# Gate logits in a bank of their own, routing ahead of the first row maxima, value projections by batch: one edit of an attention and mixture-of-experts block

## The chip, the cores and the metric

One Trainium2 chip; the program runs on one of its cores. The metric is the device time of one execution in microseconds (us), and the kernel before is given by the median of three runs. A profile is one further execution with the hardware profiler on. Engines are named as the profile names them: PE (TensorE), PEld (its weight loads), DVE (VectorE), ACT (ScalarE), POOL (GpSimd) and SP (SyncE, which here only issues DMAs).

## What is computed

x is 4 batches of 512 tokens of 128 features. It is normalised over its features, and two branches read the result: causal attention with 16 heads of 8 features, and a mixture of 16 experts in which each token goes to one expert with room for 160 tokens.

```
xn = layernorm(x)
q, k = split(xn @ qk_w + qk_b);  v = xn @ v_w
attn = softmax(causal(q k^T / sqrt(8)))
s = (resid_gain*attn + skip_gain*eye - centre_gain*uniform) v @ cproj_w
logits = xn @ gate_w.T;  expert = argmax(softmax(logits))
slot = running number of the token within its expert (dropped from 160 on)
h = relu(dispatched @ w1[e]);  y = h @ w2[e];  ans = prob * y back at the token
out = x + s * silu(ans)
```

## The kernel before, in words

Tokens lie in 16 tiles of 128, four to a batch. The program is five instruction streams, one per engine, tied by semaphores; nothing is reordered at run time. The order of each stream is written out by a small table. Attention is cut into 16 stages k (a batch and four of its heads), each of twelve steps; stage k holds the steps 12k to 12k+11, and two stages of lead-in run from step -24 to -1. In each step an engine does, in this order, its share of the second pass of stage k (`s2`: scores by key on PE L869, exponential on ACT L706, masks on POOL L584), of the first pass two stages ahead (`s1`: scores by query on PE L838, row maximum on DVE L1173 and L1177), and then of whatever the table has placed at that step with `place(kind, arg, step)`.

What the change and the prediction speak of:

- **Layer norm and transposes** (L1048 to L1072 on DVE, `turn_x` L760 on PE, `copy_xT` L650 on ACT). DVE normalises all 16 tiles; PE turns each batch into a PSUM bank of the pair `mi_bank` (uses of the pair alternate between its two banks, in the order of the list `uses`), and ACT copies it out.
- **Values and gate logits** (`project_v` L791, `copy_values` L687). One fp32 matmul per tile gives both: its right side `wvg` is v_w and the gate weights side by side, 144 columns. Three tiles share a bank, so there are six groups; the first runs right after the q and k projections, the others at steps -22 to -18.
- **Routing** on DVE: `choose_experts` (L1094, seven operations, step -17) turns logits into a one-hot choice, `count_ahead` (L810, PE, step -14) counts earlier tokens of the same expert, `number_slots` (L1123, step -14) makes the slot indices `idx`.
- **Scatter**: sixteen indirect DMAs issued by POOL (L544) write the token rows to `slot_rows`, one every second step from step -19. SP reads them back at step 18 (L487), PE turns them from step 26 (L929), and the experts follow from step 32, one every 5 steps (L941, L951). Their results are turned from step 116, SP stores them (L494), and POOL gathers them back with sixteen indirect DMAs from step 126 (L552), and weighs them from step 152 (L610).
- **Maxima of a stage** (`maxT`, one step into the stage before it): POOL splits the row maxima in three parts (L595 to L601), PE transposes them (L923), ACT copies them, SP places them with four DMAs (L463). PE's second pass of that stage needs them. PE waits at L923 for POOL, and everything behind L923 on PE waits too.
- **q and k of batch 1** (`qk`, L771, step 7): a projection on PE, two splits on ACT, one on DVE and one on POOL (L415), then six placing DMAs on SP (`place`, two steps later).

## Time and profile before

| | us |
|---|---|
| median of three runs | 283.27 |
| lowest, highest of them | 282.52, 287.43 |
| profiled execution, its own time | 285.11 |
| its span | 283.4 |
| busy: PE, DVE, ACT, POOL | 229.3, 178.3, 139.8, 126.4 |

The span is the stretch that the profile's clock covers; all stamps below are microseconds from its start. Busy PE time counts matmuls that overlap in the pipeline, and at the lower granted clock the same matmul counts longer. In the strip by slices one digit stands for 7.1 us.

### The profile page before, as it was taken

What the parts mean: (1) busy time and instruction counts of PE and PEld (TensorE: products, weight loads), DVE (VectorE), ACT (ScalarE), POOL (GpSimd) and SP (SyncE); (2) the same over time, 40 slices, a digit from 0 to 9 for tenths busy, and PEclk for the clock granted to TensorE, in tenths of its full rate; (3) what the DMA queues carried; (4) which work ended last, traced back from release to release, by engine and by line L of the source; (5) the groups of instructions that cost most, each with busy time, mean ns of one, the idle gap of its engine ahead of it and who ended that gap; (6) DMA issues with size and microseconds to landing.
All of it is one profiled execution on the core that took longest, in us unless ns stands there. A gap on an engine that the chain in (4) does not pass through costs nothing.

```text
span 283.4 us, 4759 instructions
## 1 busy us (share of the span) xinstructions
PE 229.3 (81%) x1631; PEld 111.1 (39%) x1631; DVE 178.3 (63%) x516; ACT 139.8 (49%) x276; POOL 126.4 (45%) x219
## 2 busy tenths in 40 slices
PE   5639642797889999999999999999825949698982
PEld 1326320222135555565556465645301304142441
DVE  6954762867486666676667666679922737770554
ACT  3521400155459584636475756463712535785640
POOL 6052437767967243134303340235077867513320
PEclk9965755559599999999999999999985869897999
DMA  6199301106460239423432393000611110000111
GB/s 186 40 207 285 103 12 47 49 20 164 96 180 2 77 82 239 129 76 88 136 80 76 109 226 116 0 4 1 189 27 31 37 38 20 2 25 16 40 37 37
DMA packets 29721, 23.58 MB, mean 83 GB/s; under 512 B 3057, under 2 KB 25986, under 8 KB 29698
## 3 DMA queue, kind: packets, MB, share of 16 engines
q1 hardware_dynamic: 28640, 21.20, 28.8%
q0 software_dynamic: 1024, 2.07, 2.6%
q8 instruction: 13, 0.21, 0.3%
q14 instruction: 10, 0.08, 0.1%
q10 hardware_dynamic: 34, 0.01, 0.0%
HBM read 12.09 MB, written 4.72 MB: 59 GB/s over the span
## 4 chain that ended last, share of the span: by engine, by line
PE 57%; POOL 15%; issue 10%; DVE 7%; DMA 5%; ACT 3%; SPq 1%; POOLq 0%; DVEq 0%; ACTq 0%
PE o_bank L896 11%; PE s_bank L869 11%; PE mi_bank L941 8%; PE mi_bank L951 7%; POOL xn L552 5%; POOL slot_rows L544 4%; PE s_bank L838 4%; POOL probs L584 3%; PE mi_bank L800 3%; PE mi_bank L771 2%; PE s_bank L847 2%; DMA result_rows<-slot_sb 2%; DMA stack<-parts 2%; PE mi_bank L906 2%; ACT probs L706 2%
## 5 line engine op out<-in xcount | busy, mean ns | idle before, releaser
L706 ACT ACTIVATE probs<-s_bank 128x512 f32<-128x512 f32 x160 | 91.0, 595 | 58.9 <-PE s_bank L869 58.8
L1173 DVE CUSTOM_DVE_ANT_0 s_bank<-s_bank,causal 128x512 f32<-128x512 f32 (+1 forms) x128 | 78.6, 642 | 61.5 <-PE s_bank L838 60.5
L584 POOL TENSOR_SCALAR_AFFINE_SELECT probs<-probs 128x512 f32<-128x512 f32 x64 | 40.4, 644 | 80.6 <-ACT probs L706 80.5
L838 PE MATMUL s_bank<-stack 64*128 64x512 bf16 (+3 forms) x256 | 69.4, 339 | 4.8 <-DMA stack<-parts 2.7
L869 PE MATMUL s_bank<-stack 64*128 64x384 bf16 (+3 forms) x256 | 59.7, 328 | 4.2 <-ACT probs L706 3.2
L896 PE MATMUL o_bank<-probs,v_aug 128*9 128x256 f32 (+3 forms) x512 | 48.4, 479 | 0.1
L1177 DVE TENSOR_REDUCE mx<-s_bank 128x2 f32<-128x512 f32 (+1 forms) x64 | 34.2, 553 | 4.4 <-PE s_bank L847 4.3
L869 PEld LDWEIGHTS s_bank<-stack 64*128 64x128 bf16 x256 | 16.0, 97 | 44.8 <-ACT probs L706 28.2
L923 PE MATMUL mi_bank<-identb,mx_parts 128*48 128x128 bf16 x16 | 3.9, 244 | 27.7 <-POOL mx_parts L601 27.5
L941 PE MATMUL mi_bank<-slot_xT,w_sb 128*128 128x160 f32 x128 | 25.0, 318 | 0.5 <-DVE onorm L1190 0.4
L838 PEld LDWEIGHTS s_bank<-stack 64*128 64x128 bf16 x256 | 18.3, 96 | 17.6 <-issue 5.2
L729 ACT ACTIVATE hid<-mi_bank 128x320 f32<-128x320 f32 x32 | 14.0, 437 | 17.2 <-PE mi_bank L941 15.9
L941 PEld LDWEIGHTS mi_bank<-slot_xT,w_sb 128*128 128x128 f32 x128 | 18.4, 190 | 8.2 <-issue 6.3
L951 PE MATMUL mi_bank<-hid,w_sb 128*128 128x160 f32 x128 | 21.0, 307 | 0.2
L552 POOL DMA_INDIRECT xn<-result_rows,idx x16 | 16.4, 1023 | 9.4 <-DMA result_rows<-slot_sb 5.3
L544 POOL DMA_INDIRECT slot_rows<-xn,idx x16 | 16.2, 1014 | 9.5 <-DVE idx L1144 5.2
L951 PEld LDWEIGHTS mi_bank<-hid,w_sb 128*128 128x128 f32 x128 | 17.9, 190 | 4.0 <-issue 2.7
L738 ACT ACTIVATE mx_rows<-mi_bank 48x128 bf16<-48x128 bf16 x16 | 4.2, 264 | 30.8 <-PE mi_bank L923 30.8
L847 PE MATMUL s_bank<-causal,identb 128*128 128x256 bf16 x64 | 18.7, 292 | 0.0
L1173 DVE DVE_READ_ACCUMULATOR2_ANT mx<- 128x1 f32 x128 | 18.2, 142 | 0.0
L896 PEld LDWEIGHTS o_bank<-probs,v_aug 128*9 128x9 f32 x512 | 9.8, 93 | 18.6 <-issue 13.7
L923 PEld LDWEIGHTS mi_bank<-identb,mx_parts 128*48 128x48 bf16 x16 | 1.7, 104 | 32.4 <-issue 32.4
(129 smaller groups left out, 267.0 us busy)
## 6 DMA issues: line engine op xcount, KB each, us to landing
w_sb<-in_L_ffn_w SPq DMA_DIRECT2D x32, 256.0 KB, 3.2
stack<-parts SPq DMA_DIRECT2D x24, 256.0 KB, 4.4
slot_rows<-slot_sb SPq DMA_DIRECT2D x1, 1280.0 KB, 6.9
result_rows<-slot_sb SPq DMA_DIRECT2D x1, 1280.0 KB, 6.4
x_sb<-in_L_attn_x SPq DMA_DIRECT2D x4, 256.0 KB, 4.2
stack<-mx_rows SPq DMA_DIRECT2D x64, 3.0 KB
out<-rest SPq DMA_DIRECT2D x3, 256.0 KB, 2.3
slot_rows<-xn,idx POOLq DMA_INDIRECT x16, 2.3
```

Source lines behind the costliest of these rows:

```text
L544: pool.indirect_dma_start(slot_rows, bass.IndirectOffsetOnAxis(ap=idx[:, t:t + 1].bitcast(U32), axis=0), xn[:, t, :], None, bounds_check=S ...
L552: pool.indirect_dma_start(fg[:, t, :], None, result_rows, bass.IndirectOffsetOnAxis(ap=idx[:, t:t + 1].bitcast(U32), axis=0), bounds_check ...
L584: nc.gpsimd.affine_select(out=v, in_=v, compare_op=ALU.is_ge, fill=0.0, base=0, pattern=[[0, G], [1, P]], channel_multiplier=-1).then_inc( ...
L706: nc.scalar.activation(probs[:, k % 2, i, :], s2_bank[n % S2_BANKS][:, :], ACT.Exp, scale=SCALE).then_inc(s2_free, 1)
L838: mm = nc.tensor.matmul(pt[:, n_in * w:(n_in + 1) * w], stack[rows, b, g * GP + j, 0, qt * P:(qt + 1) * P], stack[rows, b, g * GP + j, 1, ...
L847: nc.tensor.matmul(diag, identb[:, :], neg, start=False, stop=True, skip_group_check=True)\
L869: mm = nc.tensor.matmul(pt[:, at:at + w], stack[rows, b, g * GP + j, 1, kb * P:(kb + 1) * P], stack[rows, b, g * GP + j, 0, kb * P:S], sta ...
L896: mm = nc.tensor.matmul(o_bank[32 * j:32 * j + HD + 1, kb * P:S], v_aug[:, b * QT + kb, g * G + j, :], probs_of(k % 2, j, kb), start=(kb = ...
L941: mm = nc.tensor.matmul(m[:, j * CAP:(j + 1) * CAP], w1_sb[:, e % WR, at:at + P], slot_xT[:, e * CAP:(e + 1) * CAP], start=True, stop=True ...
L951: mm = nc.tensor.matmul(m[:, 0:CAP], w2_sb[:, e % WR, c, :], hid[:, e % 2, c, :], start=(c == 0), stop=(c == FC - 1))
L1173: nc.vector.tensor_tensor_reduce(bank, bank, causal[:, S - w:S], 1.0, NEG, ALU.add, ALU.max, mx[:, k % 2, half, j, qt:qt + 1]).then_inc(s1 ...
L1177: nc.vector.tensor_reduce(mx[:, k % 2, half, :, qt], scores, AX.X, ALU.max).then_inc(s1_free, 1)
```

## The change

The gate logits leave the value projection. PE computes them first, sixteen matmuls of 16 columns into one bank, `logits`, and DVE routes straight from that bank before any row maximum. Values are four groups of one batch each; group 0 follows the logits, the others stand at steps -22, -19 and -16. The last batch is normalised on ACT, with a shift that DVE prepares. DVE's low parts of q and k of batch 0 come behind the normalisation of batches 1 and 2. Slots are counted at step -23 and numbered at -21. The table then moves: scatters to steps -10 to 5, q and k of batch 1 to step 1, slot load to 8, slot transposes to 16, experts to 22 (every 5.4 steps), results to 110, gathers to 124, gating to 150.

```diff
-    V_AHEAD = 1
-    V_AT = 2
-    ROUTE_A, ROUTE_B = 7, 10
-    COUNT_APART = 3
+    V_AT, V_EVERY = 2, 3
+    EXP_AT = 6
+    COUNT_AT, NUMBER_AT = 1, 3
-    SCATTER_AT, SCATTER_EVERY = 5, 2
-    QK1_AT = 7
+    SCATTER_AT, SCATTER_EVERY = 14, 1
+    QK1_AT = 1
-    FILL_AT, FILL_EVERY = 14, 12
+    FILL_AT, FILL_EVERY = 20, 12
-    SLOTS_AT = 18
-    SLOTS_TURN = 26
-    FFN_AT = 32
-    FFN_EVERY = 5
+    SLOTS_AT = 8
+    SLOTS_TURN = 16
+    FFN_AT = 22
+    FFN_EVERY = 5.4
-    RES_TURN = 116
-    CLEAR_AT = 30
+    RES_TURN = 110
+    CLEAR_AT = 17
-    GATHER_AT, GATHER_EVERY = 126, 1.5
-    GATE_AT, GATE_EVERY = 152, 2
+    GATHER_AT, GATHER_EVERY = 124, 1.5
+    GATE_AT, GATE_EVERY = 150, 2
...
-    uses = ["xT0", "columns", "q0", "k0"] + [f"v{i}" for i in range(V_AHEAD)] + [f"xT{b}" for b in range(1, B)]
+    uses = ["xT0", "columns", "q0", "k0"] + [f"xT{b}" for b in range(1, B)] + ["logits", "v0"]
...
+            def normalise_last():
+
+                act.wait_ge(shift_ready, 1)
+                for t in range((B - 1) * QT, NT):
+                    ins = nc.scalar.activation(xn[:, t, :], x_sb[:, t, :], ACT.Identity, bias=rstd[:, 1, t:t + 1],
+                                               scale=rstd[:, 0, t:t + 1])
+                ins.then_inc(xn_ready[B - 1], 1)
...
+            def gate_logits():
+                m = take("logits")
+                pe.wait_ge(wg_ready, 1)
+                for t in range(NT):
                     if t % QT == 0:
                         wait_x_turned(pe, t // QT)
-                    mm = nc.tensor.matmul(m[:, j * (D + E):(j + 1) * (D + E)],
-                                          xnT[t // QT][:, t % QT * P:(t % QT + 1) * P], wvg[:, :],
+                    mm = nc.tensor.matmul(m[:, t * E:(t + 1) * E], xnT[t // QT][:, t % QT * P:(t % QT + 1) * P], wg[:, :],
                                           start=True, stop=True, skip_group_check=True)
-                mm.then_inc(full(f"v{i}"), 1)
+                mm.then_inc(full("logits"), 1)
+
+            def project_v(b):
+                m = take(f"v{b}")
+                if b == 0:
+                    pe.wait_ge(wv_loaded, 16)
+                for t in range(QT):
+                    mm = nc.tensor.matmul(m[:, t * P:(t + 1) * P], xnT[b][:, t * P:(t + 1) * P], wv[:, :],
+                                          start=True, stop=True, skip_group_check=True)
+                mm.then_inc(full(f"v{b}"), 1)
...
             deviations(range(1, B))
+            for b in range(1, B - 1):
+                normalise_x(b)
             split_lo(dve, nc.vector, 0)
-            for b in range(1, B):
-                normalise_x(b)
             nc.vector.memset(o_bank[:, :], 0.0).then_inc(o_filled, 1)
...
-                    for i in (VB - 2, VB - 1):
-                        wait_free(dve, f"v{i}")
-                    nc.vector.tensor_reduce(rtc[:, 0, :], lg[:, :, :], AX.X, ALU.max).then_inc(route_step, 1)
+                    wait_full(dve, "logits")
+                    nc.vector.tensor_reduce(rtc[:, 0, :], logits, AX.X, ALU.max).then_inc(route_step, 1)
...
+            logits = mi_bank[use_of["logits"] % 2][:, 0:NT * E].rearrange("p (t e) -> p t e", e=E)
+            for j in range(6):
+                choose_experts(j)
```

How the rows move is shown at three places. The first is PE's lead-in, from behind the q and k projections of batch 0: the kernel before, then the change. `wvg` is the joined right side, `wg` the gate's and `wv` the values'; `xn` rows are transposes, `onehot` rows the count.

```order
L771 MATMUL mi_bank<-slot_xT,wqk 128x512 x2
L800 MATMUL mi_bank<-wvg,slot_xT 128x144 x3
L764 MATMUL mi_bank<-identf,xn 128x128 x12
L838 MATMUL s_bank<-stack 128x512 x3
L800 MATMUL mi_bank<-wvg,slot_xT 128x144 x3
L838 MATMUL s_bank<-stack 128x512
```

```order
L775 MATMUL mi_bank<-slot_xT,wqk 128x512 x2
L768 MATMUL mi_bank<-identf,xn 128x128 x12
L801 MATMUL mi_bank<-wg,slot_xT 128x16 x8
L801 MATMUL mi_bank<-wg,attn 128x16 x8
L810 MATMUL mi_bank<-wv,slot_xT 128x128 x4
L847 MATMUL s_bank<-stack 128x512 x2
L824 MATMUL mi_bank<-onehot,before 128x256
L828 MATMUL mi_bank<-onehot,onesb 128x240
```

The sixteen gate matmuls and four value matmuls now stand ahead of the first scores, and the count stands behind the second score tile, where before it came behind the eleventh.

The second place is POOL from the first split of maxima (stage 0) to the third (stage 2), before and then changed. The rows `mx_parts<-mx` and `mx_rest` are the splits, `slot_rows` the scatters, `parts<-rest` the low parts of q and k of batch 1.

```order
L544 DMA slot_rows<-xn,idx 2560x128 x5
L595 CAST mx_parts<-mx 128x4x4
...
L544 DMA slot_rows<-xn,idx 2560x128 x6
L595 CAST mx_parts<-mx 128x4x4
...
L584 AFFINE_SELECT probs<-probs 128x4x128
L544 DMA slot_rows<-xn,idx 2560x128 x2
L584 AFFINE_SELECT probs<-probs 128x4x128 x2
L544 DMA slot_rows<-xn,idx 2560x128
L415 TENSOR_TENSOR parts<-rest,parts 128x512 x2
L584 AFFINE_SELECT probs<-probs 128x4x128
L544 DMA slot_rows<-xn,idx 2560x128 x2
L595 CAST mx_parts<-mx 128x4x4
```

```order
L593 CAST mx_parts<-mx 128x4x4
...
L541 DMA slot_rows<-xn,idx 2560x128 x12
L412 TENSOR_TENSOR parts<-rest,parts 128x512 x2
L593 CAST mx_parts<-mx 128x4x4
...
L541 DMA slot_rows<-xn,idx 2560x128
L582 AFFINE_SELECT probs<-probs 128x4x128
L541 DMA slot_rows<-xn,idx 2560x128 x3
L582 AFFINE_SELECT probs<-probs 128x4x128 x3
L593 CAST mx_parts<-mx 128x4x4
```

No scatter stands ahead of the first split any more; twelve and the low parts stand between the first and the second, where six scatters stood, and four before the third, where five stood with the low parts.

The third place is POOL at the gathers (`xn<-result_rows`), from the first one to the split of stage 12's maxima, before and then changed.

```order
L552 DMA xn<-result_rows,idx 128x128
L584 AFFINE_SELECT probs<-probs 128x4x128 x2
L552 DMA xn<-result_rows,idx 128x128
L584 AFFINE_SELECT probs<-probs 128x4x128
L552 DMA xn<-result_rows,idx 128x128 x3
L595 CAST mx_parts<-mx 128x4x4
```

```order
L549 DMA xn<-result_rows,idx 128x128 x2
L582 AFFINE_SELECT probs<-probs 128x4x128 x2
L549 DMA xn<-result_rows,idx 128x128 x2
L582 AFFINE_SELECT probs<-probs 128x4x128
L549 DMA xn<-result_rows,idx 128x128 x2
L593 CAST mx_parts<-mx 128x4x4
```

Six gathers now stand ahead of that split instead of five. The last turn of expert results is at step 114 instead of 120, the first gather at 124 instead of 126, so ten steps lie between them where there were six.

## Rows read from the trace of the kernel before

**Rows 1.** The page: busy tenths of PE and its granted clock, in forty slices.
```profile
PE   5639642797889999999999999999825949698982
...
PEclk9965755559599999999999999999985869897999
```
**Rows 2.** Windows: stretch, length, busy us (instructions) of each engine, granted clock, DMA.
```profile
40.00:47.00 7.00, 0.00 (x0) 0.00 (x0) 0.49 (x2) 0.00 (x0) 5.55 (x9) 0.50 0.14 47
...
209.00:214.00 5.00, 0.00 (x0) 0.00 (x0) 0.00 (x0) 0.00 (x0) 4.21 (x5) 0.71 0.16 39
```
**Rows 3.** Timeline of the lead-in on PE, ACT and DVE: start, us, engine, line, operation.
```profile
11.64 1.00 PE L800 MATMUL mi_bank<-wvg,slot_xT 128*128 128x144 f32 x6 [0.85 <-DVE rest L1062]
16.49 2.14 PE L764 MATMUL mi_bank<-identf,xn 128*128 128x128 f32 x8 [0.37 <-DVE xn L1070]
26.71 1.81 PE L800 MATMUL mi_bank<-wvg,attn 128*128 128x144 f32 x6
31.25 0.28 ACT L691 ACTIVATE v_aug<-mi_bank 128x128 f32<-128x128 f32 x1
```
**Rows 4.** The one-column matmuls of the bias turn, L783: duration ns min/median/max, starts.
```profile
L783 PEld LDWEIGHTS mi_bank<-identf,brow x4: 187/187/241, 8.0 to 8.4; 1*128 1x128 f32 x4
```
**Rows 5.** Timeline, routing on DVE and the count on PE.
```profile
32.00 0.42 DVE L1099 TENSOR_REDUCE rtc<-lg 128x16 f32<-128x256 f32 x1
35.36 1.80 PE L819 MATMUL mi_bank<-onehot,onesb 128*128 128x240 bf16 x15
38.68 0.17 DVE L1144 TENSOR_SCALAR idx<-rtc 128x16 int32<-128x16 f32 x1
```
**Rows 6.** Timeline, POOL's splits and scatters and the row maxima of stage 1.
```profile
46.08 0.23 POOL L595 CAST mx_parts<-mx 128x16 bf16<-128x16 f32 x1
47.65 1.01 POOL L544 DMA_INDIRECT slot_rows<-xn,idx  x1 [0.48 <-issue]
48.16 0.70 DVE L1173 CUSTOM_DVE_ANT_0 s_bank<-s_bank,causal 128x512 f32<-128x512 f32 x1 [7.67 <-PE s_bank L838]
53.80 0.43 DVE L1177 TENSOR_REDUCE mx<-s_bank 128x2 f32<-128x256 f32 x1 [0.23 <-PE s_bank L847]
54.08 0.97 POOL L544 DMA_INDIRECT slot_rows<-xn,idx  x1 [0.30 <-issue]
55.04 0.23 POOL L595 CAST mx_parts<-mx 128x16 bf16<-128x16 f32 x1
65.20 2.27 POOL L415 TENSOR_TENSOR parts<-rest,parts 128x512 bf16<-128x512 f32 x2 [1.42 <-ACT parts L667]
```
**Rows 7.** Timeline, PE in stages 0 and 1, and SP's slot load.
```profile
56.27 0.27 PE L923 MATMUL mi_bank<-identb,mx_parts 128*48 128x128 bf16 x1 [1.54 <-POOL mx_parts L601]
60.09 3.78 PE L771 MATMUL mi_bank<-slot_xT,wqk 128*128 128x512 f32 x4
71.96 0.27 PE L923 MATMUL mi_bank<-identb,mx_parts 128*48 128x128 bf16 x1 [2.80 <-POOL mx_parts L601]
73.99 1.47 PE L896 MATMUL o_bank<-probs,v_aug 128*9 128x384 f32 x8
76.14 0.80 SPq L487 DMA_DIRECT2D slot_sb<-slot_rows  x1
```
**Rows 8.** DMA from issue to landing, us min/median/max, of all that touch slot_rows.
```profile
DMA to landing us min/median/max: 2.2/2.3/7.2
```
**Rows 9.** Timeline at the gathers, with the store's DMA from the chain.
```profile
197.45 0.66 PE L929 MATMUL mi_bank<-identf,slot_xT 128*128 128x128 f32 x4
198.93 6.42 DMA result_rows<-slot_sb
206.23 1.10 POOL L552 DMA_INDIRECT xn<-result_rows,idx  x1 [5.34 <-DMA result_rows<-slot_sb]
214.25 0.21 POOL L595 CAST mx_parts<-mx 128x16 bf16<-128x16 f32 x1
215.47 0.27 PE L923 MATMUL mi_bank<-identb,mx_parts 128*48 128x128 bf16 x1 [7.96 <-POOL mx_parts L601]
```

More of the change, by code:

```diff
@@ L101, in attention_moe_block @@
     start = -LAG * S1N
-    for i in range(V_AHEAD, VB):
-        place("v", i, start + V_AT + i - V_AHEAD)
+    place("count", 0, start + COUNT_AT)
+    for b in range(1, B):
+        place("v", b, start + V_AT + (b - 1) * V_EVERY)
     place("prefix", 0, start + PREFIX0_AT)
-    for j in range(6):
-        place("choose", j, start + ROUTE_A)
-    place("gate_exp", 0, start + ROUTE_A + 5)
-    place("count", 0, start + ROUTE_A + COUNT_APART)
+    place("gate_exp", 0, start + EXP_AT)
     for j in range(5):
-        place("number", j, start + ROUTE_B)
+        place("number", j, start + NUMBER_AT)
     for j in range(3):
@@ L890, in weigh_values @@
                 if kb == 0:
+                    if g == 0:
+                        wait_free(pe, f"v{b}")
                     if k == 0:
@@ L1057, in deviations @@
                                                op0=ALU.add, op1=ALU.mult).then_inc(rstd_ready, 1)
+                if turn:
+                    last = slice((B - 1) * QT, NT)
+                    dve.wait_ge(rstd_ready, 2)
+                    nc.vector.scalar_tensor_tensor(out=rstd[:, 1, last], in0=mv[:, last, 0], scalar=-1.0,
+                                                   in1=rstd[:, 0, last], op0=ALU.mult, op1=ALU.mult)\
+                        .then_inc(shift_ready, 1)
             def split_rest(b, i):
```

66 lines of the change are left out of this document (28 added, 38 removed).

## The prediction

> **What bounds the kernel now.** I read the strip by slices first. PE is at 8 or 9 tenths from slice 10 to slice 27 (71 to 198 us) at full clock; before and behind that stretch it is broken up, and there its granted clock falls to 5 tenths, which is 1.2 GHz of the two levels 1.2 and 2.4 [rows 1]. So the middle is bound by PE, whose work this change keeps, and time can only come from the ends. The windows name the two holes: from 40 to 47 us and from 209 to 214 us PE has no instruction at all and POOL is busy 5.55 and 4.21 us [rows 2]. Then I followed POOL. The first hole: POOL issues five scatters, and only behind them splits the maxima of stage 0, at 46.08 [rows 6]. The second: POOL reaches its first gather, waits 5.34 us for the store of the expert results, issues five gathers, and splits stage 12's maxima at 214.25; PE stands 7.96 us at its turn of them, from 207.5 to 215.47 [rows 9]. Stages 0 and 1 also hang on POOL: PE waits 1.54 and 2.80 us for the next two splits [rows 7].
>
> **The sum, part by part.** I follow one point in the order of both kernels after the other; T0 and T1 are the starts of POOL's splits for stages 0 and 1.
>
> *Normalisation and transposes.* Four tiles leave DVE for ACT, at 0.28 us each by the ACT row of that shape [rows 3], 1.1 us beside DVE's own eight. The transposes end at 18.63 before (16.49 + 2.14, at half clock [rows 3]). I take 17.9; the bounds are 16.5, if all run at full clock behind an earlier last batch, and 18.6. The low parts of batch 0 come later by eight tiles, about 2.2 us, and so do the last two placing DMAs. The cover is the work that PE now does before its first scores; gone, it costs up to 2.2 us.
>
> *Gate logits.* An fp32 matmul is two instructions here (x6 for three tiles [rows 3]), so sixteen tiles are 32. No row has 16 columns. The nearest below has one column: four instructions start between 8.0 and 8.4, 0.13 us apart, and each weight load lasts 187 ns [rows 4]. The nearest above has 144: six in 1.00 us, or in 1.81 at half clock [rows 3]. I take 0.13 at full and 0.25 at half clock, so 4.2 to 8.0 us. PE now idles from its projection of q and k until batch 1 is normalised, since no values fill the hole at 11.64, so the transposes begin at the lower level; before, PE was at it in all of slice 3, though nearly always busy there [rows 1]. I take 6.2, between the two, and the logits end at 24.1. The Trainium skill, in "TensorE: Matmul & The Clock Gate", section Back-to-back issue gap, puts an isolated matmul of up to 64 columns at about 60 array cycles, whatever its width; by that figure alone the 32 would take 0.8 us and the sum would end 5.4 us lower, at 271.4. The one-column row, at 0.13 us apart, speaks for the weight load instead.
>
> *Routing.* Choosing is 3.1 us on DVE (32.00 to 35.09, just ahead of the count on PE [rows 5]), so it ends at 27.2, while PE does the four value tiles, eight instructions of 0.14 to 0.3. The count is 2.0 us at half clock, 1.4 taken [rows 5]; numbering is 1.7 (37.16 to 38.85 [rows 5]) and falls between the fourth and fifth maximum. Ten maxima take 6.1 us back to back (48.16 to 54.23 [rows 6]), so twelve take 7.3. The twelve value tiles still among them hold DVE back by 1.3 at full clock. 27.2 + 7.3 + 1.7 + 1.3 = 37.5, which I round up to **T0 = 38.0**, for part of it runs at half clock. The bounds are 35.0 with all of it at full and 42.0 with all at half clock. Before it was 46.08, so T0 comes 8.1 us earlier.
>
> *The scatters take most of that back.* From T0 to the first scatter is 1.57 us, and scatters are 1.286 apart (six starts, 47.65 to 54.08 [rows 6]). Twelve of them and the low parts (2.27 us [rows 6]) now lie ahead of the second split: T1 = 38.0 + 1.6 + 15.4 + 2.3 = 57.3, where it was 55.04. PE's turn of these maxima moves from 56.27 to 58.5, 2.2 later. The projection of q and k, 3.78 us [rows 7], hides in that wait; before, it stood behind the turn. Between the turns for stages 1 and 2 lay 15.7 us (56.27 to 71.96), of which 3.8 goes and 2.0 of the 2.80 us wait (five scatters and the low parts become four scatters), and 1.8 comes back as matmuls at half clock after the longer idle. The second turn is at 70.2, and the first slot transpose, 3.5 us of stage 1 behind it (71.96 to 75.46 [rows 7]), could start at 73.7.
>
> *Slots.* The last scatter starts at about 64.0, ends at 65.0 and lands 2.3 later; the load takes 7.2 (the longest of that row [rows 8]), and SP is free by then, its placing DMAs for batch 1 having been issued. The slots are there at 74.5, so PE waits 0.8. At this point of the order the kernel before stood at 75.46: **-1.0 us**. SP's load was at 76.14 then [rows 7] and lay in the shade.
>
> *The middle.* The same PE work follows in another order. Before, the stretch from 75.46 to 78 ran at half clock (slice 10 [rows 1]); now PE has been busy since 58.5 apart from 0.8. I count **-1.0**, with 0 and -1.5 as ends. PE would then stand ready at stage 12's turn at 207.5 - 2.0 = 205.5.
>
> *The gathers.* From the last turn of results (ends 198.1) to PE's stand at 207.5 lie twelve steps of pure attention, 9.4 us, or 0.78 a step [rows 9]. There are eighteen now, so that last turn ends at 205.5 - 14.1 = 191.4. Copy, store and landing took 7.25 us (198.11 to 205.35 [rows 9]), so the results are out at 198.7; POOL comes to step 124, nine steps ahead of the turn, at 198.5. The wait of 5.34 shrinks to 0.2. From the first gather to the split took 8.0 us with five gathers (206.23 to 214.25 [rows 9]); the sixth adds 1.3, by the spacing of the scatters [rows 6]. Stage 12's split starts at 198.7 + 9.3 = 208.0 and not at 214.25, 6.2 earlier, of which 2.0 was counted above: **-4.2**.
>
> *Behind it* POOL has ten gathers to issue where it had eleven. POOL is not always last there, so I count -0.3, with 0 and -1.3 as ends.
>
> **Sum:** -1.0 - 1.0 - 4.2 - 0.3 = -6.5 us. The profiled execution took 285.11 (span 283.4), 1.84 above the median, so it would take 278.6; the median of 283.27 goes to **276.8**. From T0 to the end of the slot load the chain is POOL's alone, so what T0 misses by is passed on one for one: 273.8 to 280.8 by its bounds.
>
> **Rivals.**
> - *PE's clock comes back early.* If the level has risen again by the first gate matmuls, T0 is 35 to 36.5, the middle gives 1.5 and the tail up to 1.3: 272 to 275. For it: PE has no gap from the first transpose of batch 1 on, if the last batch is early. Against: slices 3 to 8, nearly all at half clock [rows 1]. A mechanism of this kernel that ends in the same place: the 16-column matmuls cost next to nothing beside the one-column row's 0.13 us, T0 is about 33, and the sum is 272. That is what the width rule named above would make of it; the row leaves it 3 in 100.
> - *Not faster beyond what can be told.* T0 lands at 40 to 42: all logits at half clock, values behind them too, and the second split at 59 to 61. 279 to 281. Slices 3 to 8 speak for it.
> - *The gather wait stays.* If pure attention steps take 0.6 us and not 0.78, ten steps are 6 us, below the 7.25 of the store: POOL waits 1.3, and PE, arriving faster, stands as much longer at the turn. 279.4 with as much again for the sixth gather.
> - *Slower than before.* The slot load and its transposes have lost their slack: the transposes stand at step 16, not 26, and PE and all experts stand behind them. The load may be issued with placing DMAs of batch 1 still in flight. If it queues behind them for as long again as it takes alone, 7.2 us [rows 8], the slots are there at 81.7 and everything follows: 276.8 + 7.2 = 284.0. It decides from 81 us on. Against it: the low parts, the last thing that the placing DMAs wait for, are ready at 57, ten us ahead of the load.
>
> **Chances.** The forecast's own case (T0 of 36.5 to 40; 275 to 279) has 0.42, the early clock 0.22 with the 0.03 in it, the late T0 0.18, the gather wait 0.08, slower 0.10. The likeliest gives 276.8. The range is 271.5 to 283.5: it holds the first four cases, less what unseen costs and gains may add at either end (0.06 each), and leaves out most of the last. A change of 2% (5.7 us, about what a measurement of this kernel can tell from none) lies at 277.6 and 288.9. Faster by more: 0.28 of the forecast's case and nearly all of the early clock, together 0.49; slower by more 0.04, the slower case with T0 late as well; within 0.47.
>
> **What would show it.** In the changed profile: the gate matmuls ending near 24 and an idle stretch of PE before them; the first split near 38 with no scatter ahead of it; twelve scatters, then a split near 57 for which PE waits; the q and k projection of batch 1 ahead of that wait; a short wait of PE at the first slot transpose near 74.5; the first gather near 199 with hardly a wait, and PE's stand at stage 12's turn cut from 7.96 to some 4 us (206 to 209). It is wrong if the first split is outside 35 to 42, if POOL still waits several us for the store, or if PE finds a new wait in the middle, for slots or for weights of the experts.

## The result: a little slower than before, and outside the range

| | kernel before | the change |
|---|---|---|
| median of all runs, us (20 runs each) | 285.18 | 286.83 |
| lowest, highest | 282.52, 287.77 | 285.09, 292.18 |
| ratio to the kernel before | | 1.0069, 95% [1.0042, 1.0096] |

The forecast was 276.8, with a range of 271.5 to 283.5. The change is 0.7% slower. Ten more runs of it, beside other kernels, gave 1.0082 [1.003, 1.0134]. Some executions of every kernel come out more than 1.5% above its fastest; the ratios here leave them out, medians and ranges do not, and the first profile of the change and those of fill and lead_fill_2 are of such executions.

The first profile of the change (290.43 us, span 288.4) is left aside. A second one, from the run again below, took 285.38 (span 283.6), next to 285.11 (span 283.4) of the kernel before. Rows of the change come from the second one, unless a sentence says otherwise. `L934` in it is `L923` before (PE's turn of a stage's maxima), `L593` is `L595` (POOL's split), `L940` is `L929` for the slots, and `L541` the scatters.

The page of the change, busy time and strips, to be read beside [rows 1]:

```profile
PE 232.3 (82%) x1663; PEld 116.4 (41%) x1663; DVE 177.6 (63%) x513; ACT 141.8 (50%) x272; POOL 125.3 (44%) x219
...
PE   5469779249398989999999999999875949698983
...
PEclk9955885757979999999999999999996859797996
```

PE's hole has moved from slice 6 (40 to 47 us) to slices 7 and 8, and a new one stands in slice 10 (71 to 78), in which PE is busy 3 tenths of the time; before, it was busy 8 there. The gap near the gathers has got narrower.

I cut the execution at two places that stand in the same order in every kernel here: PE's turns of the maxima of stage 2 and of stage 11. All the numbers are starts of those rows, and the end of the span.

| kernel | turn of stage 2 | from there to turn of stage 11 | from there to the end |
|---|---|---|---|
| before | 71.96 | 126.4 | 85.0 |
| the change, forecast | 70.2 | 126.2 | 80.5 |
| the change, measured | 71.65 | 131.1 | 80.9 |

So the gathers and what is behind them gave 4.2 us of the 4.5 forecast. The middle took back 4.7, where the forecast had a small gain, and the lead-in gave 0.3 where 1.8 was forecast. That is +0.2 by these two executions. The ratio of all runs says +2 us; the runs of the change that it counts lie between 285.0 and 288.3, and this profile is from their lower end.

The gathers first, as the timeline of the change has them (start, us, engine, line, operation, and in brackets the wait and what ended it), against [rows 9]:

```profile
205.29 1.09 POOL L549 DMA_INDIRECT xn<-result_rows,idx  x1 [0.19 <-issue]
...
214.59 0.21 POOL L593 CAST mx_parts<-mx 128x16 bf16<-128x16 f32 x1
...
215.81 0.27 PE L934 MATMUL mi_bank<-identb,mx_parts 128*48 128x128 bf16 x1 [3.84 <-POOL mx_parts L599]
```

POOL's wait of 5.34 us for the store is gone (the 0.19 is issue time; the store, issued at 198.03, took 6.0 us and had landed), the split comes 9.3 us behind the first gather (forecast 9.3), and PE stands 3.84 and not 7.96.

Now the lead-in and the slots, timeline of POOL, then SP and PE:

```profile
39.40 0.20 POOL L593 CAST mx_parts<-mx 128x16 bf16<-128x16 f32 x1 [7.83 <-DVE mx L1197]
...
58.59 0.20 POOL L593 CAST mx_parts<-mx 128x16 bf16<-128x16 f32 x1
...
65.16 0.97 POOL L541 DMA_INDIRECT slot_rows<-xn,idx  x1 [0.30 <-issue]
...
69.49 0.79 SPq L484 DMA_DIRECT2D slot_sb<-slot_rows  x1
...
59.80 0.27 PE L934 MATMUL mi_bank<-identb,mx_parts 128*48 128x128 bf16 x1 [8.57 <-POOL mx_parts L599]
71.65 0.22 PE L934 MATMUL mi_bank<-identb,mx_parts 128*48 128x128 bf16 x1 [1.01 <-POOL mx_parts L599]
77.78 0.60 PE L940 MATMUL mi_bank<-identf,slot_sb 128*128 128x128 f32 x2 [3.74 <-DMA slot_sb<-slot_rows]
```

T0 was 39.40 (forecast 38.0, bounds 35 to 42), T1 19.2 behind it (forecast 19.3). PE stood 8.57 us for T1. The slots made PE wait 3.74 us, not 0.8.

Windows of the change over the new hole and what follows (stretch, length, busy us and count of PE, PEld, DVE, ACT, POOL, granted clock, DMA share, GB/s), and under them the waits of PE from the turn of stage 2 to that of stage 11:

```profile
71.65:77.78 6.13, 1.91 (x17) 0.42 (x17) 1.96 (x7) 1.95 (x4) 4.32 (x8) 1.00 0.77 209
77.78:82.50 4.72, 4.72 (x36) 2.47 (x37) 1.25 (x4) 2.80 (x5) 0.38 (x1) 0.64 0.00 0
82.50:90.14 7.64, 6.64 (x52) 3.50 (x52) 5.12 (x14) 5.19 (x11) 6.08 (x9) 1.00 0.00 1
```

```profile
PE mi_bank L940 <- DMA slot_sb<-slot_rows: 3.7, 1, 3.7
PE mi_bank L934 <- POOL mx_parts L599: 2.6, 4, 1.0
```

Before the slot transposes PE is busy 1.91 us of 6.13. Behind them it has 4.72 us without a gap, but the granted clock is 0.64 on average, so part of that runs at 1.2 GHz. This is a second price of the same wait. The kernel before has such a stretch too, at another place:

```profile
71.96:78.00 6.04, 5.78 (x42) 1.38 (x44) 3.06 (x10) 3.25 (x7) 5.96 (x9) 0.50 0.33 72
```

In the kernel before, the view of the waits shows 2.8 us for POOL (one wait, at the turn of stage 2 [rows 7]) and none for the slots. From the turn of stage 2 to that of stage 11 PE is busy 124.4 us before and 123.3 in the change. So what the middle lost is idle time of PE: 2.0 us before, 7.8 in the change, of which 3.7 are for the slots and 1.6 for POOL's splits of stages 3, 4 and 10.

### The profile page after: what moved, and what is told of

It is laid out like the page before. It is cut to its first block, busy times and chain, and to the rows that moved or that the text cites. A ratio compares the mean times of both kernels' runs of the same rounds, so it can differ in the third digit from the quotient of the medians.

```text
span 288.4 us, 4819 instructions
## 1 busy us (share of the span) xinstructions
PE 239.5 (83%) x1663; PEld 120.6 (42%) x1663; DVE 178.0 (62%) x513; ACT 141.9 (49%) x272; POOL 125.2 (43%) x219
## 3 DMA queue, kind: packets, MB, share of 16 engines
HBM read 12.09 MB, written 4.72 MB: 58 GB/s over the span
## 4 chain that ended last, share of the span: by engine, by line
PE 55%; POOL 19%; issue 10%; DVE 7%; DMA 5%; ACT 3%; POOLq 0%; DVEq 0%; ACTq 0%; SPq 0%
PE o_bank L907 11%; PE s_bank L878 10%; PE mi_bank L952 7%; PE mi_bank L962 6%; POOL xn L549 4%; POOL probs L582 4%; POOL slot_rows L541 4%; PE s_bank L847 3%; PE mi_bank L810 3%; DMA slot_sb<-slot_rows 3%; PE mi_bank L801 2%; PE s_bank L856 2%; PE mi_bank L940 2%; ACT probs L710 2%; PE mi_bank L917 2%
## 5 line engine op out<-in xcount | busy, mean ns | idle before, releaser
L878 PE MATMUL s_bank<-stack 64*128 64x384 bf16 (+3 forms) x256 | 60.4, 328 | 4.2 <-ACT probs L710 3.9
L907 PE MATMUL o_bank<-probs,v_aug 128*9 128x256 f32 (+3 forms) x512 | 47.5, 472 | 0.1
L934 PE MATMUL mi_bank<-identb,mx_parts 128*48 128x128 bf16 x16 | 3.8, 235 | 22.3 <-POOL mx_parts L599 22.0
L962 PEld LDWEIGHTS mi_bank<-hid,w_sb 128*128 128x128 f32 x128 | 17.9, 190 | 3.4 <-issue 2.6
L856 PE MATMUL s_bank<-causal,identb 128*128 128x256 bf16 x64 | 19.4, 302 | 0.0
L541 POOL DMA_INDIRECT slot_rows<-xn,idx x16 | 15.8, 990 | 5.3 <-issue 5.3
L593 POOL CAST mx_parts<-mx 128x16 bf16<-128x16 f32 x16 | 3.2, 198 | 27.1 <-DVE mx L1197 27.1
```

Of the source, the lines that this page charges most:

```text
L541: pool.indirect_dma_start(slot_rows, bass.IndirectOffsetOnAxis(ap=idx[:, t:t + 1].bitcast(U32), axis=0), xn[:, t, :], None, bounds_check=S ...
L856: nc.tensor.matmul(diag, identb[:, :], neg, start=False, stop=True, skip_group_check=True)\
L878: mm = nc.tensor.matmul(pt[:, at:at + w], stack[rows, b, g * GP + j, 1, kb * P:(kb + 1) * P], stack[rows, b, g * GP + j, 0, kb * P:S], sta ...
L907: mm = nc.tensor.matmul(o_bank[32 * j:32 * j + HD + 1, kb * P:S], v_aug[:, b * QT + kb, g * G + j, :], probs_of(k % 2, j, kb), start=(kb = ...
L962: mm = nc.tensor.matmul(m[:, 0:CAP], w2_sb[:, e % WR, c, :], hid[:, e % 2, c, :], start=(c == 0), stop=(c == FC - 1))
```

## The experiments

There were sixteen runs: twelve new kernels, three of them a second time, and the change once more. Each ratio is to the kernel before on the same chip. The times in microseconds come from four chips, on which the median of the kernel before was 285.17, 285.19, 283.77 and 285.24, so a difference of 1 us between runs on different chips says little. The expectations were on record before the runs.

**port: GpSimd's clearing of the slot tile held back.** In the change, the clearing of `slot_sb` waits for the last batch's normalisation, as it did before. That batch is now ACT's and is ready earlier than batch 2, which is DVE's, so the clearing runs beside DVE.

```diff
             pool.wait_ge(xn_ready[B - 1], 1)
+            pool.wait_ge(xn_ready[B - 2], 1)
```

> Changed kernel; POOL's clearing of slot_sb waits for DVE's batch 2 (the last that DVE normalises) as well as for ACT's batch 3. Theory A (the clearing on POOL, released 2 us earlier by ACT, blocks DVE's normalisation of batch 2, which took 3.11 us for four tiles): the transposes of batches 2 and 3 start near 15.9 and not at 17.85, the gate logits end near 24.7 and not 26.6, T0 (POOL's first split) is near 41.5 and not 43.4, and the time falls by about 2 us, to the level of the kernel before. Rival (DVE is slow there for another reason, such as its own reads): DVE's tiles still take over 2 us longer, T0 stays at 43.4, no change.

Measured: 285.34 (283.14 to 291.83), ratio 1.0007 [0.994, 1.0075]. Timeline of the change, then of port:

```profile
13.36 4.21 DVE L1087 TENSOR_SCALAR xn<-x_sb,mv,rstd 128x128 f32<-128x128 f32 x8
...
15.18 2.31 POOL L532 MEMSET slot_sb<- 128x2560 f32 x1 [9.60 <-ACT xn L695]
...
17.63 0.69 PE L768 MATMUL mi_bank<-identf,xn 128*128 128x128 f32 x2 [1.99 <-DVE xn L1087]
```

```profile
13.31 2.14 DVE L1088 TENSOR_SCALAR xn<-x_sb,mv,rstd 128x128 f32<-128x128 f32 x8
...
15.57 2.23 POOL L533 MEMSET slot_sb<- 128x2560 f32 x1 [9.98 <-DVE xn L1088]
```

The same eight normalisations take 4.21 us with the clearing beside them and 2.14 without, and PE's gap of 1.99 us among the transposes goes. The runs clock and scatter, where the clearing is not held either, show 4.21 and 4.22; the nine kernels that hold it show 2.13 or 2.14. The Trainium skill, "SBUF — State Buffer", section Who interferes with whom, says that a `tensor_scalar` of DVE in a two-port mode and a GpSimd instruction take one pair of ports in turn, the later one standing still until the first has ended; the trace agrees, since DVE lost 2.1 us to a clearing of 2.3. The 2.1 us of DVE did not all reach the end. PE's logits ended 2.1 us earlier (24.3 against 26.4), but T0 came at 38.36 against 39.40, the turn of stage 2 at 71.31 against 71.65, and the span was 284.0 against 283.6. The ratios, 1.0007 and 1.0069, allow the 2 us of the expectation, but their intervals overlap; a gain in time is not shown.

**clock: PE kept busy ahead of the first transposes.** `keep_clock(8)` is eight matmuls whose result is not used; the clearing is not held back here.

```diff
+            keep_clock(8)
             for b in range(1, B):
                 turn_x(b)
```

> Changed kernel plus eight filler matmuls on PE between the q and k projections of batch 0 and the transposes of batch 1, where PE now idles from 11 to 14.8 us. Theory A (that hole, which the first value group filled before, brings the clock down for the whole lead-in, and this is what T0 was late by): the granted clock stays 1.0 at least up to 20 us, the logits take about 4 us and not 7, T0 is 38 to 40 and not 43.4, the time falls 3 to 5 us. Rival (the clock falls anyway in the second hole, 15.3 to 17.85, which waits for DVE): logits still at 7 us, T0 at 43, no change.

Measured: 288.94 (287.58 to 289.85), 1.0156 [1.0102, 1.021]. The rival was right on the rows, though not on the time: no change was expected, and it got slower. The transposes of batch 1 ran at the higher level, but PE then waited 2.45 us for batch 2, and the logits took 7 us as without the filler, at a granted clock of 0.50:

```profile
14.36 0.66 PE L768 MATMUL mi_bank<-identf,xn 128*128 128x128 f32 x4 [1.95 <-DVE xn L1088]
...
19.27 3.60 PE L801 MATMUL mi_bank<-wg,slot_xT 128*128 128x16 f32 x16
```

The logits ended at 26.3 as in the change (26.4); T0 was 1.2 us later all the same. From the end of the logits to T0 it took 14.3 us at a granted clock of 0.77, where the change took 13.0 at 0.86. Whether the filler did that is not shown: ten profiles of kernels with this lead-in, clock among them, took 14.0 to 14.3 (port, slots_late, lead_b, lead_fill, slots_fill, slots_fill_2, spread, spread_fill, no_gather).

**scatter: the scatters five steps earlier.**

```diff
-    SCATTER_AT, SCATTER_EVERY = 14, 1
+    SCATTER_AT, SCATTER_EVERY = 9, 1
```

> Changed kernel with the scatters five steps earlier, so that five stand ahead of the first split and seven between the first and the second; slot indices are ready at 36.9 and POOL idles from 31.8 to 43.4. Theory A (between T0 and the slot load the chain is POOL's scatter train, one for one): T0 slips to 44 at most, T1 comes at 57 and not 62.6, slots land 5 to 6 us earlier, PE does not wait at its first slot transpose, and the time falls 4 to 6 us. Rival (PE is the limit by then and merely idles less): T1 earlier but the second turn and the end by at most 2 us.

Measured: 286.25 (285.9 to 289.65), 1.0092 [1.002, 1.0164]. My theory failed, and part of it was wrong before any run: with this edit eleven scatters, not seven, stand between the first split and the second, so that all sixteen and the low parts are ahead of the second. T1 came at 59.95 and not at 57 (port: 57.54). The last scatter was issued at 56.76, 7.4 us earlier than in port, yet the slot load went out at the same time:

```profile
56.76 0.97 POOL L541 DMA_INDIRECT slot_rows<-xn,idx  x1 [0.30 <-issue]
57.74 2.27 POOL L412 TENSOR_TENSOR parts<-rest,parts 128x512 bf16<-128x512 f32 x2
...
64.79 4.19 SPq L444 DMA_DIRECT2D stack<-parts  x6
69.44 0.79 SPq L484 DMA_DIRECT2D slot_sb<-slot_rows  x1
...
78.92 1.11 PE L940 MATMUL mi_bank<-identf,slot_sb 128*128 128x128 f32 x4 [3.73 <-DMA slot_sb<-slot_rows]
```

SP issues in order. Ahead of the load stand the maxima of stage 1 and the six placing DMAs of batch 1, and SP was at the latter from 64.79 to 68.98. So the load is held from two sides. In port SP was free at 67.07 and the load waited 2.2 us more for the scatters to land; in the change SP was free at 68.46, 1.0 us ahead of the load; here the scatters had landed and SP's own queue held it, which ran later since the second split did. The load itself then took 9.4 us from issue to landing, and 8.2 in the change, where the forecast had 7.2 from [rows 8].

**gather_b: the kernel before, its gathers alone moved.**

```diff
-    GATHER_AT, GATHER_EVERY = 126, 1.5
+    GATHER_AT, GATHER_EVERY = 130, 1.25
```

> The kernel before with its gathers four steps later and closer (from step 130, every 1.25 steps), nothing else. Theory A (the wait of 5.34 us of POOL for the store of the results is worth what I took, about 4 us of PE's stand at stage 12's turn): POOL waits under 1 us, the stand falls from 7.96 to 4 or less, the time falls 3 to 4 us. Rival (the sixteen gathers end no earlier, so the wait only moves to the stage behind): the stand at stage 12's turn shrinks, those for stages 13 and 14 grow, under 1 us in all.

Measured: 280.8 (279.2 to 284.24), 0.9855 [0.9783, 0.9926], and a second time (gather_b_2, expected 0.981 to 0.989) 283.09 (279.24 to 285.3), 0.9838 [0.9755, 0.992].

```profile
203.77 1.10 POOL L552 DMA_INDIRECT xn<-result_rows,idx  x1 [0.96 <-DMA result_rows<-slot_sb]
...
208.73 0.26 PE L923 MATMUL mi_bank<-identb,mx_parts 128*48 128x128 bf16 x1 [3.68 <-POOL mx_parts L601]
224.58 0.27 PE L923 MATMUL mi_bank<-identb,mx_parts 128*48 128x128 bf16 x1 [5.66 <-POOL mx_parts L601]
```

The stand at stage 12 falls from 7.96 to 3.68, that at stage 13 grows from 3.85 to 5.66, and the end comes 3.4 us earlier behind the turn of stage 11 (81.6 against 85.0). One line of the table, moved the other way than in the change, gives most of what the change's late part was to bring, and costs nothing elsewhere.

**again: the change once more.** 

> The change as it is, once more beside the others. Both theories: 286.8 (285.5 to 288), the ratio to the kernel before between 1.003 and 1.011, with a profile whose places agree with the first one's to 0.5 us up to the turn of stage 2 (76.4).

Measured: 287.82 (285.04 to 290.96), 1.0082 [1.003, 1.0134]. The time is as expected; the place in the profile is not: the turn of stage 2 was at 71.65 and not at 76.4. Of the 4.8 us between the two profiles 4.7 lie ahead of that turn.

**slots_late: port with the slot transposes and experts six steps later.**

```diff
-    SLOTS_TURN = 16
-    FFN_AT = 22
-    FFN_EVERY = 5.4
+    SLOTS_TURN = 22
+    FFN_AT = 28
+    FFN_EVERY = 5
```

> The run named port (the change, with GpSimd's clearing of the slot tile held back until DVE has normalised batch 2) with the slot transposes six steps later (22, not 16) and the experts from step 28 every 5 steps, not from 22 every 5.4; the slot load stays at step 8. Theory A: the early slot transposes make the loss of the middle: in port PE stood 3.58 us for them, and the granted clock was 0.53 from 77.2 to 82.0 and PE waited 1.0 us at the turn at 90.10. With the wait gone and the clock kept, the turn of stage 11 comes 5 us earlier than port's 202.69, near 197.5, and the time is 285.3 - 5 = 280 (278.5 to 281.5). Rival: PE waits elsewhere for as long, since the scores it then runs into wait for the maxima that POOL splits: the turn of stage 11 stays at 201 or later, 284 to 286.

Measured: 283.45 (282.25 to 286.87), 0.9969 [0.9927, 1.0011]; turn of stage 11 at 200.73. Only 2 of the 5 us came, which is what the rival had. The wait for the slots is gone, and another is there, for POOL at the turn of stage 3:

```profile
79.22 1.80 POOL L517 MEMSET stack<- 128x2048 f32 x1
80.96 1.80 POOL L520 MEMSET stack<- 128x2048 f32 x1
...
83.30 0.20 POOL L594 CAST mx_parts<-mx 128x16 bf16<-128x16 f32 x1
...
84.51 0.22 PE L935 MATMUL mi_bank<-identb,mx_parts 128*48 128x128 bf16 x1 [3.16 <-POOL mx_parts L600]
```

POOL comes to the split straight from two clearings of `stack`, 3.6 us. It is the step of the change that the prediction never spoke of: `FILL_AT` from 14 to 20. At step 14 the clearings stand right behind the split of stage 2, where POOL has time; at 20 they stand ahead of that of stage 3. So they do in the change itself, where the wait for the slots lies ahead of them and can hide a part of their price (PE waits 1.00 us at that turn, at 90.14):

```profile
84.85 1.80 POOL L517 MEMSET stack<- 128x2048 f32 x1
86.59 1.80 POOL L520 MEMSET stack<- 128x2048 f32 x1
```

**fill: port with the clearings at steps 14 and 26, as before.**

```diff
-    FILL_AT, FILL_EVERY = 20, 12
+    FILL_AT, FILL_EVERY = 14, 12
```

> Port with GpSimd's two pairs of clearings of `stack` (1.80 us each, 3.6 for a pair) back at steps 14 and 26, as in the kernel before; the change puts them at 20 and 32, just ahead of the splits of stages 3 and 4. In port they ran from 84.81 to 88.35 and the split followed at 88.89, and PE waited 1.00 and 0.45 us for the splits of stages 3 and 4. Theory A: the clearings are part of the middle's loss in the change: both waits vanish, the turn of stage 11 comes 1.5 to 2.5 us earlier than 202.69, the time is 285.3 - 1.5 = 283.8 (283 to 284.5). Rival: while PE stands for the slots anyway, the waits are in the shade of something else (the row maxima of DVE); they go on under the name of DVE, and the time stays at 285.3.

Measured: 284.37 (281.64 to 288.39), 0.9986 [0.9938, 1.0034], not told apart from port. The waits at stages 3 and 4 went, and from the turn of stage 2 to that of stage 11 it took 129.3 us, where port took 131.4, 2.1 us as expected. The time allows that and does not show it. lead_b and lead_fill below differ by the clearings alone, and there it was 4.2 us.

**slots_fill: both.** 

> The run slots_late (slot transposes at step 22, experts from 28) with the clearings at steps 14 and 26. In slots_late the wait for the slots was gone but PE stood 3.16 us at the turn of stage 3, for the split behind the clearings (79.22 to 82.70, split at 83.30), so only 1.9 of the 5 us expected came. Theory A: the two delays are in series and hid each other; with both gone the turn of stage 11 comes 3 us earlier than 200.73 and the time is 283.45 - 3 = 280.5 (279.5 to 281.5). Rival: the row maxima or a lower clock level of PE take the place of the clearings, and it stays at 283.

Measured: 278.24 (277.04 to 283.4), 0.9795 [0.9701, 0.9888]. It was the first version with the change's lead-in that was faster than both kernels. The time fell by more than expected; the middle fell by 3.3 us against slots_late, where 3 was expected. Run a second time (slots_fill_2):

> The fastest run so far once more, side by side with the others. Theory A: 0.980 of the kernel before (0.975 to 0.985), below gather_b_2 by up to 0.005: once the slots and the clearings are out of the way, the lead-in is worth 1 to 2 us. Rival: the lead-in is worth nothing, and it equals gather_b_2 within 0.003.

280.99 (276.91 to 283.7), 0.9866 [0.9802, 0.9931]. This is above the 0.985 of theory A and within 0.003 of gather_b_2, as the rival said. In slots_fill the clearings stand behind the split of stage 2, and neither the slots nor the next turn hold PE for long:

```profile
68.18 1.80 POOL L517 MEMSET stack<- 128x2048 f32 x1
...
74.28 0.60 PE L941 MATMUL mi_bank<-identf,slot_sb 128*128 128x128 f32 x4
79.40 0.22 PE L935 MATMUL mi_bank<-identb,mx_parts 128*48 128x128 bf16 x1 [1.45 <-POOL mx_parts L600]
```

Windows of it from the turn of stage 2 to the first slot transpose and on to the turn of stage 3:

```profile
68.39:74.28 5.89, 5.42 (x59) 2.15 (x60) 4.89 (x17) 4.96 (x10) 5.81 (x8) 1.00 0.70 199
74.28:79.40 5.12, 3.67 (x29) 1.71 (x28) 3.34 (x9) 2.91 (x6) 4.89 (x11) 1.00 0.01 2
```

The clock stays at its upper level through both. The middle, in the terms of the table above:

| kernel | slot transposes | clearings at | stage 2 to stage 11, us |
|---|---|---|---|
| port | 16 | 20 | 131.4 |
| slots_late | 22 | 20 | 129.1 |
| fill | 16 | 14 | 129.3 |
| slots_fill | 22 | 14 | 125.9 |
| slots_fill_2 | 22 | 14 | 125.9 |
| lead_b | 26 | 20 | 129.8 |
| lead_fill | 26 | 14 | 125.6 |
| before | 26 | 14 | 126.4 |
| no_gather | 22 | 14 | 124.9 |
| spread | 30 | 20 | 134.1 |
| spread_fill | 30 | 26 | 131.1 |

The first repair moves the experts with the slot transposes, so it is not the transposes alone. Either repair alone gives some 2 us, both give 5.5, more than the sum. The two waits stand one behind the other on PE, and what PE does not wait for at the slots it partly waits for at the turn of stage 3.

**lead_b: the change's lead-in, the late table of gather_b; lead_fill: the same with the clearings at 14.**

> Port's lead-in (routing first, scatters at steps -10 to 5, q and k of batch 1 at step 1) with the late table of the kernel before (slot load 18, slot transposes 26, experts 32 every 5, results 116) and the gathers of the run gather_b (130, every 1.25 steps). It tells the lead-in from the table. Theory A: the lead-in by itself is no gain, since what the first split wins is given back by twelve scatters ahead of the second: port's turn of stage 2 was at 71.31, gather_b's at 70.23. Then the time is gather_b's 280.8 plus 1 or less, 280 to 282. Rival: the lead-in is worth something behind that point (the q and k projection of batch 1 is out of the way), and it ends at 277 to 279. Second rival: it costs, at 283 or more.

> The run lead_b (the change's lead-in with the late table of gather_b) with the clearings at steps 14 and 26: now lead-in, scatters and the early q and k projection are all that differs from gather_b (280.8). In lead_b PE waited 2.67 and 0.98 us at the turns of stages 3 and 4 behind the clearings, and its turn of stage 4 was at 97.90, gather_b's at 93.96. Theory A: both waits go, 283.3 - 3.3 = 280, so the lead-in alone is worth within 1 us of nothing. Rival: 282.5 or more, the lead-in costs by itself (sixteen more weight loads and matmuls, PE at the lower clock level for longer).

Measured: lead_b 283.27 (282.69 to 284.88), 0.997 [0.9929, 1.0011]; lead_fill 278.8 (275.19 to 281.75), 0.9849 [0.9759, 0.994]. By its number lead_b fell to the second rival, that the lead-in costs (283 or more). The rows give another reason: PE waits 2.67 and 0.98 us at the turns of stages 3 and 4, behind the clearings, and with these moved lead_fill has 0.41 and none, and its middle is 4.2 us shorter. Its time was 1 us below its expectation, but on a chip on which the kernel before was 1.4 us faster. Run a second time as lead_fill_2:

> The change's lead-in, scatters and early q and k projection with the late table of gather_b and the clearings at 14 and 26, once more. Theory A: 0.981 (0.975 to 0.985), the same as slots_fill_2, since from the turn of stage 2 on both took 125.6 and 125.9 us to the turn of stage 11. Rival: 0.985 or more, equal to gather_b_2, and the lead-in is worth nothing.

282.97 (277.61 to 286.99), 0.9818 [0.9722, 0.9914]. The interval holds the theory's 0.981 and the rival's 0.985.

**spread: scatters in every second step; spread_fill: the same with the clearings at 26 and 38.**

> Port's lead-in with one scatter in every second step (steps -10 to 20) and not in each, so six stand ahead of the split of stage 1 and six ahead of that of stage 2, where twelve and four stood; the slot load goes to step 23, the slot transposes to 30, the experts to 36 every 4.8 steps, the results to 116, the gathers to 130 every 1.25, the gating to 152. Theory A: the twelve scatters ate the gain of the early first split. Six fewer at 1.28 us each: T1 at 57.5 - 7.7 = 50, the turn of stage 2 near 64.5 and not 71.3, and with nothing to wait for in the middle the time is gather_b's 280.8 less 5 or 6: 275.5 (274 to 278). Rival: PE is short of work at other places, DVE's row maxima above all (ten of a stage take 6.1 us, and before the first split they are all there is), or the denser experts lengthen the middle: 279 to 283.

> The run spread (scatters in every second step, late table) with the clearings behind the split of stage 3, at steps 26 and 38. In spread GpSimd had no gap between the splits of stages 2 and 3 (63.44 to 78.31: four scatters, prefix sums, clearings 3.65) and PE stood 6.16 us for the latter. Theory A: 3.65 us less on that chain puts the turn of stage 3 at 76 and not at 79.53, against 81.01 in gather_b, and the time at 284.7 - 3.5 = 281 by the median, with a profile of 277 to 278 in span. Rival: the slots (landed at 83.5 in spread) or DVE take over: no gain against spread.

Measured: spread 284.7 (281.28 to 290.35), 0.9985 [0.9924, 1.0046]; spread_fill 279.48 (278.82 to 283.24), 0.9823 [0.973, 0.9916]. The first was expected at 275.5 and the second at 281. In spread the turn of stage 2 was at 64.65, as expected, over 3 us ahead of all others. From there to the turn of stage 3 it took 14.9 us, where the kernel before took 11.5, since POOL still had four scatters, prefix sums and clearings to do, and PE stood for the split:

```profile
75.97 1.82 POOL L520 MEMSET stack<- 128x2048 f32 x1
77.72 0.65 POOL L583 TENSOR_SCALAR_AFFINE_SELECT probs<-probs 128x512 f32<-128x512 f32 x1
78.31 0.21 POOL L594 CAST mx_parts<-mx 128x16 bf16<-128x16 f32 x1
...
79.53 0.27 PE L935 MATMUL mi_bank<-identb,mx_parts 128*48 128x128 bf16 x1 [6.16 <-POOL mx_parts L600]
```

Spreading POOL's work does not remove it: what no longer stands ahead of the second split stands ahead of the fourth. Moving 3.65 us of clearings behind that split took the wait from 6.16 to 2.67 us. The turn of stage 3 is not all that was lost: from it to that of stage 11 spread took 119.2 us and spread_fill 119.7, the kernel before 114.9. PE was busy 117.6 us of it in both and 114.0 before, at a granted clock of 0.97 and not 1.00, so part is the lower level behind the wait. Whether the experts at every 4.8 steps, which the rival named, take the rest was not tried.

**no_gather: slots_fill with the late part of the change undone.**

```diff
-    RES_TURN = 110
-    GATHER_AT, GATHER_EVERY = 124, 1.5
-    GATE_AT, GATE_EVERY = 150, 2
+    RES_TURN = 116
+    GATHER_AT, GATHER_EVERY = 126, 1.5
+    GATE_AT, GATE_EVERY = 152, 2
```

> The run slots_fill with the last part of the change undone: results turned from step 116, gathers from 126, gating from 152, as in the kernel before. Theory A: the gather part is what makes this kernel faster than the one before, the lead-in and the rest giving little: GpSimd waits some 5 us again for the store of the results, PE stands 8 us at the turn of stage 12 where it stood 4.39, and the time is slots_fill's plus 4: 0.9795 + 0.014 = 0.993 of the kernel before (0.989 to 0.998). Rival: the lead-in gives 2 or 3 us of its own, and it stays at 0.984 or below.

Measured: 281.11 (279.51 to 288.44), 0.9893 [0.9831, 0.9956], at the lower end of what theory A had (0.989 to 0.998) and above the rival's 0.984. POOL's wait and PE's stand are back:

```profile
200.67 1.10 POOL L550 DMA_INDIRECT xn<-result_rows,idx  x1 [4.89 <-DMA result_rows<-slot_sb]
...
209.92 0.27 PE L935 MATMUL mi_bank<-identb,mx_parts 128*48 128x128 bf16 x1 [7.50 <-POOL mx_parts L600]
```

Its last part took 84.6 us from the turn of stage 11, as the kernel before (85.0) and not as slots_fill (81.1) or slots_fill_2 (79.1). By ratios the part is worth 1.0 points against the first run of slots_fill and 0.3 against the second; the intervals overlap, so its size in the median is not settled, though the rows agree in every profile. What is left of no_gather, 1.1% below the kernel before, comes from what stands ahead of that: by its profile 3.6 us up to the turn of stage 2 (68.33 against 71.96) and 1.5 in the middle (124.9 against 126.4).

## Why the prediction was wrong, step by step

- **T0: right within its bounds, off in size.** 39.40 for 38.0. The transposes ended at 19.4 and not at 17.9, since DVE ran into POOL's clearing (2.1 us, not foreseen), and the logits took 7.0 us (19.43 to 26.44) and not 6.2. What followed took 13.0 us and not the 13.9 taken. That is the luck of this execution: the ten profiles of other kernels took 14.0 to 14.3, with which T0 would have been at 40.5. With the clearing held back, T0 was 35.3 to 38.6 in the seven profiles named in the next but one item (no_gather and slots_late the ends). The logits account for up to 3.1 us of such differences.
- **Twelve scatters and the low parts ahead of the second split: right.** 19.2 us for 19.3.
- **The turn of stage 2 at 70.2: 71.65,** late by what T0 was late. With the clearing held back, seven profiles (port, slots_late, lead_b, slots_fill, slots_fill_2, no_gather, lead_fill) have it at 68.3 to 71.6, with a mean of 69.7; the three profiles with the lead-in of before have 71.96, 70.23 and 72.34, a mean of 71.5.
- **The slots at 74.5 with a wait of 0.8: wrong.** They were there at 77.8 with 3.74. T0 gave 1.2 of the 3.3 us. From the start of the last scatter to the load's issue went 4.3 us and not 3.3 (65.16 to 69.49), and the load took 8.2 and not 7.2. The term "-1.0" was +2.3 (77.78 against 75.46). That the chain is POOL's alone from T0 to the slots, so that T0's miss is passed on one for one, did not hold either: SP's queue can hold the load (scatter), and port gained 1.0 us at T0 and 0.5 at the slots.
- **The middle at -1.0: wrong, and with T0's share taken out of the slots the costliest step.** From the place of the first slot transpose in the change (75.46 in the kernel before) to the turn of stage 11 the kernel before takes 122.9 us, the change 124.9, so this is +2.0. Two things were missed. One is the clearings of `stack` at step 20: the table's line was in the diff, and I did not price it, although POOL was the engine on which I had found every wait. The other is that PE's wait ends in work at the lower clock (0.64 from 77.78 to 82.50), so the half-clock stretch that I had counted as saved [rows 1] only moved.
- **The gathers at -4.2 and what is behind them at -0.3: right.** -4.2 together, and by the way that was forecast: no wait for the store, 9.3 us from the first gather to the split, and a stand of 3.84 us.
- **The rivals.** The slower case came true in sign and in place, a late slot load, at 77.8 and not at 81.7; but the reason given, a load queued behind placing DMAs in flight, is a small part of it: the load took 1.0 us more than in the kernel before (2.2 in scatter), not 7.2 more, and the rest is its late issue. It had a chance of 0.10 and no room for a clearing. The other three did not come: the logits ran at the lower level, T0 was below 40, and POOL did not wait for the store.

The sum by the second profile: T0 1.2, the slots 2.1 more, the middle 3.0, the gathers 0.4, together 6.7 us above the forecast, which is the distance of 283.6 from the forecast's 276.9 in span. The median lies another 2 us higher against the kernel before. No profile shows where that part is; it is open. The 13.0 us behind the logits, 1 us below ten other profiles, may be some of it; that is not shown.

**What stays open** is what the routing-first lead-in is worth by itself. Against gather_b (0.9855 and 0.9838), lead_fill had 0.9849 and 0.9818, and slots_fill 0.9795 and 0.9866: somewhere from a loss of 0.3% to a gain of 0.6%, inside the intervals. The turn of stage 2 (69.7 against 71.5, with single profiles of both kinds 3 us apart) speaks for a gain of 1.8 us, and no_gather for one of 1% together with the middle; neither settles it. All of them beat the kernel before by 1 to 2%. gather_b does so with one line.

## What to carry to other kernels

Walk a moved table down one engine at a time, and price every instruction that shifts, a clearing too: behind a split it cost nothing here, ahead of it up to its whole length to whoever waited for the split (2.1 to 4.2 us for two pairs of 3.6). When an engine's work is handed to another, look for the waits that relied on it ending last; here a clearing got loose and ran into DVE. And where two waits stand in a row on the bound engine, undo both before judging either: one alone gave 2 us, both gave 5.5.

## What the runs showed of the hardware

- The 32 fp32 instructions of the sixteen 128x16 gate matmuls started 0.22 us apart in the change and in port, where the granted clock was 0.50 over them, and 0.12 us apart in lead_b, where it was 0.94. Timeline of port, then of lead_b:

```profile
17.31 3.59 PE L802 MATMUL mi_bank<-wg,slot_xT 128*128 128x16 f32 x16
20.74 3.57 PE L802 MATMUL mi_bank<-wg,attn 128*128 128x16 f32 x16
```

```profile
18.87 2.05 PE L802 MATMUL mi_bank<-wg,slot_xT 128*128 128x16 f32 x16
20.77 1.98 PE L802 MATMUL mi_bank<-wg,attn 128*128 128x16 f32 x16
```

  So 32 of them take 3.9 us or 7.0; the code of the two is the same up to there, and the clock level is what differs. The one-column matmuls [rows 4], 0.13 us apart, had the price at the upper level right. The Trainium skill's figure in "TensorE: Matmul & The Clock Gate", section Back-to-back issue gap, of about 60 cycles for an isolated narrow matmul, would have been 0.8 us for the 32. The section also says that this isolated spacing leaves the weight load aside and is too low at small widths; the rows agree, with 3.9 us.
- At which of its levels PE runs in the lead-in differs from one execution to the next of one and the same code. The projections of q and k took 1.96 us in slots_fill and 3.57 in slots_fill_2, with a granted clock of 1.00 and 0.53 from 8.8 to 12.4 us. In lead_b they took 3.63 us and the logits 3.9, in port 1.95 and 7.0.
- The slot load took 6.9 to 9.4 us from issue to landing. In the nine profiles in which SP had issued the last placing DMA of batch 1 less than 2.5 us before, it was 7.4 to 9.4 (9.4 in scatter, 0.5 us behind it); in seven with over 6 us between, 6.9 to 7.2.
